# Linear attention moved from the prologue of a graph block into the slots of its edge loop

## The edit

Edge lists and edge attributes are loaded first, on their own, and the edge tables are made while x loads, with the two residual passes over the attributes put between the statistics. The node pass keeps no KV and no xnT in SBUF: the transposed rows go to a DRAM table. Keys are made transposed, two tiles at a time, only for their maxima. The second bfloat16 part is made by ScalarE instead of VectorE, stores go in pairs of tiles, and the loop over tiles is unrolled. The initial rows of the state table are written after the node pass. Context, fold and mix are done in the edge loop, one slot in each step: 50 "kv" slots (keys and values of one tile made again, exponentials, context of the tile before added to ctx_sum by VectorE), one "last", four "fold" and 50 "mix" slots. A slot's matmuls stand at u = 1, 2 and 3, its exponentials at u = 3, and VectorE's read at u = 4. They use the bank of the group's sums, so the first message piece waits for the read.

```diff
+        FIRST_USE = {"kv": 0, "last": NT, "fold": NT + 1, "mix": NT + 5}
+        FOLDS = 4
+        sbank = bank[6]
+        def use_of(slot):
+            return FIRST_USE[slot[0]] + slot[1]
+        def steps_of(eng, pair):
+            pair(0, ("kv", 0), ("kv", 1))
+            with eng.Fori(1, SL - 1) as i:
+                pair(i, ("kv", 2 * i), ("kv", 2 * i + 1))
+            pair(SL - 1, ("kv", NT - 2), ("kv", NT - 1))
+            pair(SL, ("last", 0), ("fold", 0))
+            pair(SL + 1, ("fold", 1), ("fold", 2))
+            pair(SL + 2, ("fold", 3), None)
+            with eng.Fori(SL + 3, 2 * SL + 2) as i:
+                pair(i, ("mix", 2 * i - 2 * SL - 6), ("mix", 2 * i - 2 * SL - 5))
+            pair(2 * SL + 2, ("mix", NT - 2), ("mix", NT - 1))
+            pair(2 * SL + 3, None, None)
+        assert 2 * SL + 4 == G // 2 - 1
...
+            sp.dma_start(nat_dst[:, :].bitcast(I32), dst.rearrange("(g e) -> g e", e=GE)).then_inc(f_nat[0], 16)
+            sp.dma_start(nat_src[:, :].bitcast(I32), src.rearrange("(g e) -> g e", e=GE)).then_inc(f_nat[2], 16)
+            sp.wait_ge(s_const, FIRST)
+            sp.dma_start(nat_next[0:G - 1, :], dst.rearrange("(g e) -> g e", e=GE)[1:G, 0:1]).then_inc(f_nat[1], 16)
+            sp.dma_start(nat_ea[:, :], edge_attr_3.rearrange("(g e) c -> g (e c)", e=GE)).then_inc(f_nat[3], 16)
+            sp.wait_ge(s_wload, WEIGHT_LOADS * 16)
             for i in range(LOADS):
                 part = slice(i * PER_LOAD, (i + 1) * PER_LOAD)
                 for rows in SPLIT:
                     sp.dma_start(X[rows, part, :], x_tiles[rows, part, :]).then_inc(s_xload[i], 16)
...
+            for q in range(NT // 2):
+                node_rows = node_table[q * PT:(q + 1) * PT, :].rearrange("(b p) c -> p b c", p=T)
+                window_rows = window_table[q * PT:(q + 1) * PT, :].rearrange("(b p) c -> p b c", p=T)
+                sp.wait_ge(s_hrow, 2 * q + 2)
+                for rows in SPLIT:
+                    sp.dma_start(node_rows[rows, :, :], hrow[rows, q % 2, :, :]).then_inc(s_hst[q % 2], 16)
+                sp.wait_ge(s_wp, 2 * q + 2)
+                sp.wait_ge(s_wb, 2 * q + 2)
+                sp.wait_ge(s_wd, 2 * q + 2)
+                for rows in SPLIT:
+                    sp.dma_start(window_rows[rows, :, :], wrow[rows, q % 2, :, :]).then_inc(f_wst[q % 2], 16)
+                sp.wait_ge(s_xnTs, 2 * q + 2)
+                sp.dma_start(xnT_table[:, :, q * PT:(q + 1) * PT], xnTs[q % 2]).then_inc(s_tab[q % 2], 16)
...
+                def step(i, par, slot, more=True):
+                    load(2 * i + par + 2, par)
+                    sp.wait_ge(f_G[par], 16 * J * i + 16 * J)
+                    load_sources(2 * i + par + 2, par)
+                    load_breaks(2 * i + par + 2, par)
+                    if more:
+                        load_places(2 * i + par + 3, 1 - par)
+                    if par and slot is not None and slot[0] in ("kv", "mix"):
+                        last_pair = isinstance(i, int) and slot[1] == NT - 1
+                        if not last_pair:
+                            fetch(slot[0], i + 1 if slot[0] == "kv" else i - SL - 2)
+                        elif slot[0] == "kv":
+                            first_mix()
+                    store(2 * i + par, par)
...
+            def node_rows(t):
+                pe.wait_ge(s_xnTs, t + 1)
+                if t >= 4:
+                    pe.wait_ge(s_hrow, t - 3)
+                for k in range(KC):
+                    mm = pe.matmul(bank[2 + t % 4][0:T, 0:HR], xnTs[t // 2 % 2][:, k, t % 2 * T:(t % 2 + 1) * T],
+                                   Wnode[:, k, :], start=(k == 0), stop=(k == KC - 1))
+                mm.then_inc(s_rows, 1)
+            def keys(q):
+                if q >= 2:
+                    pe.wait_ge(s_kr, q - 1)
+                for k in range(KC):
+                    mm = pe.matmul(bank[6 + q % 2][:, 0:PT], Wqkv[:, k, QK:2 * QK], xnTs[q % 2][:, k, :],
+                                   start=(k == 0), stop=(k == KC - 1))
+                mm.then_inc(s_kt, 1)
+            turn(0)
+            for t in range(NT):
+                if t + 1 < NT:
+                    turn(t + 1)
+                node_rows(t)
+                if t % 2:
+                    keys(t // 2)
...
+            def context():
+                return pe.matmul(sbank[:, 0:QK + 1], kx, vx, start=True, stop=True)
+            def keys_values(b, k):
+                mm = pe.matmul(sbank[0:T, 2 * QK:4 * QK], xs[:, k, b * T:(b + 1) * T], Wqkv[:, k, QK:3 * QK],
+                               start=(k == 0), stop=False)
+                if k == KC - 1:
+                    mm = pe.matmul(sbank[0:T, 2 * QK:3 * QK], ones[0:1, 0:T], nkmax[:, :], start=False, stop=True)
+                return mm
...
+            def mix_rows(b, k):
+                mm = pe.matmul(sbank[0:T, 0:D], xs[:, k, b * T:(b + 1) * T], Wmix[:, k, :], start=(k == 0), stop=False)
+                if k == KC - 1:
+                    mm = pe.matmul(sbank[0:T, 0:D], ones[0:1, 0:T], bias_row[:, :], start=False, stop=True)
+                return mm
...
+            def attend(slot, b, chunk):
+                kind, n = slot
+                if chunk == 1:
+                    pe.wait_ge(m_sr, use_of(slot) + 1)
+                    if kind == "kv" and not (isinstance(n, int) and n == 0):
+                        pe.wait_ge(m_ke, n)
+                        pe.wait_ge(m_kv, n)
+                        context()
+                    if kind == "last":
+                        pe.wait_ge(m_ke, NT)
+                        pe.wait_ge(m_kv, NT)
+                        context().then_inc(m_sw, 1)
+                if chunk == 2:
+                    if kind == "fold":
+                        fold(n).then_inc(m_sw, 1)
+                    if kind in ("kv", "mix"):
+                        pe.wait_ge(m_xl, 8 * (n - b) + 16 + (16 * SL if kind == "mix" else 0))
+                    if kind == "kv":
+                        keys_values(b, 0)
+                    if kind == "mix":
+                        mix_rows(b, 0)
+                if chunk == 3:
+                    if kind == "kv":
+                        keys_values(b, 1).then_inc(m_sw, 1)
+                    if kind == "mix":
+                        mix_rows(b, 1).then_inc(m_sw, 1)
...
-                def add_messages(gy, py, piece):
+                def add_messages(gy, py, piece, slot):
+                    if slot is not None and piece == 0:
+                        pe.wait_ge(m_sr, use_of(slot) + 2)
                     pe.wait_ge(f_v, VN * gy + piece + 1)
                     pe.wait_ge(f_M, VN * gy + piece + 1)
                     if piece == 0:
...
+                        if slot is not None and u in (1, 2, 3):
+                            if u == 1:
+                                pe.wait_ge(f_P, gy + 1)
+                            attend(slot, py, u)
...
+            def second_part(t):
+                ac.wait_ge(s_wa, t + 1)
+                ac.activation(wrow[:, t // 2 % 2, t % 2, HD:2 * HD], wres[:, t % 2, :], ACT.Copy).then_inc(s_wb, 1)
...
+            def exponentials(t):
+                ac.wait_ge(m_sw, t + 1)
+                ac.activation(kx, sbank[0:T, 2 * QK:3 * QK], ACT.Exp).then_inc(m_ke, 1)
+                ac.activation(vx[:, 0:QK], sbank[0:T, 3 * QK:4 * QK], ACT.Copy).then_inc(m_kv, 1)
...
+                        if slot is not None and slot[0] == "kv" and u == 3:
+                            exponentials(slot[1])
...
+            def third_part(t):
+                ve.wait_ge(s_wb, t + 1)
+                ve.tensor_tensor(wres[:, t % 2, :], wres[:, t % 2, :], wrow[:, t // 2 % 2, t % 2, HD:2 * HD],
+                                 ALU.subtract).then_inc(s_wc, 1)
+                ve.wait_ge(s_wc, t + 1)
+                ve.tensor_copy(wrow[:, t // 2 % 2, t % 2, 2 * HD:3 * HD], wres[:, t % 2, :]).then_inc(s_wd, 1)
+            def largest(q):
+                ve.wait_ge(s_kt, q + 1)
+                ve.tensor_reduce(kparts[:, q:q + 1], bank[6 + q % 2][:, 0:PT], AX.X, ALU.max).then_inc(s_kr, 1)
+            def rest_of(n):
+                ve.wait_ge(f_sp, n + 1)
+                ve.tensor_tensor(nat_ea[:, :].rearrange("g (e c) -> g c e", c=3),
+                                 nat_ea[:, :].rearrange("g (e c) -> g c e", c=3),
+                                 nat_part[n].rearrange("g (c e) -> g c e", c=3), ALU.subtract).then_inc(f_res, 1)
+            for part in range(LOADS):
+                ve.wait_ge(s_xload[part], 16 * SPLITS)
+                part_stats(part, part)
+                if part in (2, 5):
+                    rest_of(part // 3)
+            rsqrt_all(0)
...
+            def read_s(slot):
+                kind, n = slot
+                ve.wait_ge(m_sw, use_of(slot) + 1)
+                ve.wait_ge(m_sr, use_of(slot) + 1)
+                if kind == "kv":
+                    ve.wait_ge(m_kv, n + 1)
```

(192 more changed lines are left out.)

541 lines of the change are left out of this document (189 added, 352 removed).

## What the kernel has to compute

```python
xn = layernorm(x)                                  # (6250, 256)
# graph attention, 8 heads of 32
h = (xn @ W.T).reshape(n, H, D)
h_src, h_dst = h[src], h[dst]
enc = relu(edge_attr @ edge_W.T + edge_b).reshape(-1, H, D)
alpha = leaky(sum(h_src * a_src) + sum(h_dst * a_dst) + sum(enc * h_dst))
ex = exp(alpha - segment_max(alpha, dst)[dst])
gnn = segment_sum(h_src * (ex / segment_sum(ex, dst)[dst])[..., None], dst) + bias
# linear attention, 4 heads of 32; softmax of the keys over all nodes
q, k, v = split(xn @ W_qkv);  q = q * 32 ** -0.5;  k = softmax(k, over nodes)
mix = concat(q @ (k.T @ v)) @ W_out + b_out
x = x + gnn + mix
# expert layer: two of 8 experts, chosen from the mean row
x = x + ffn(layernorm(x))
```

## Where the time went without the edit

| what | value |
|---|---|
| time, median of 3 | 3552.43 us (3551.55 to 3554.89) |
| the profiled execution's own span | 3548.5 us |
| PE busy | 2644.7 us (75%) |
| DVE busy | 2638.5 us (74%) |
| POOL busy | 2193.8 us (62%) |
| ACT busy | 1708.3 us (48%) |
| indirect gathers, 1650 of them | 2118.7 us on POOL, 1284 ns each |
| chain that ended last | PE 40%, DVE 33%, issue 14%, ACT 7% |
| DMA | 401.53 MB, mean 113 GB/s |

### Profiler output for the unedited kernel

The page is one execution under the profiler, slowest core; times in us unless marked ns, Lnnn a source line. Parts: engine busy times, 40 slices in busy tenths (PEclk is TensorE's granted clock), DMA queues, the critical chain, the costliest instruction groups (busy, mean ns, idle before and its releaser), DMA issues.

```text
span 3548.5 us, 60939 instructions
## 1 busy us (share of the span) xinstructions
PE 2644.7 (75%) x10478; PEld 1697.3 (48%) x10478; DVE 2638.5 (74%) x5850; ACT 1708.3 (48%) x4267; POOL 2193.8 (62%) x1786
## 2 busy tenths in 40 slices
PE   3775477777777777777777777777777777179998
PEld 2564244444444444444444444444444444178887
DVE  6846588888888888888888888888888888634445
ACT  1322455555555555555555555555555555034443
POOL 1101578888888888888888888888888887300000
PEclk9967577787787778778777877877787787559999
DMA  5351455555555555555555555555555554300000
GB/s 128 117 148 40 124 128 135 131 128 133 134 128 130 136 131 128 134 133 129 130 135 131 128 133 134 128 131 135 131 128 134 134 127 119 80 24 18 17 17 20
DMA packets 402690, 401.53 MB, mean 113 GB/s; under 512 B 204278, under 2 KB 335937, under 8 KB 402229
## 3 DMA queue, kind: packets, MB, share of 16 engines
q0 software_dynamic: 211200, 226.32, 26.2%
q1 hardware_dynamic: 191469, 174.98, 18.8%
HBM read 348.04 MB, written 50.44 MB: 112 GB/s over the span
## 4 chain that ended last, share of the span: by engine, by line
PE 40%; DVE 33%; issue 14%; ACT 7%; DVEq 2%; DMA 2%; SPq 1%; ACTq 0%; POOL 0%; POOLq 0%
PE bank L1007 18%; DVE early L1524 8%; DVE shared L1597 7%; ACT early L1177 6%; DVE early L1518 4%; PE encP L968 4%; PE hdP L1089 2%; PE bank L1089 2%; PE encP L1078 2%; PE bank L1010 2%; PE hdP L1078 2%; PE bank L999 2%; DVE early L1582 1%; PE encP L910 1%; DVE early L1556 1%
## 5 line engine op out<-in xcount | busy, mean ns | idle before, releaser
L767 POOL DMA_INDIRECT shared<-node_table,src_g x1650 | 2118.7, 1284 | 543.4 <-issue 528.0
L1007 PE MATMUL bank<-shared 125*128 125x264 f32 x3300 | 988.4, 449 | 139.2 <-DVE shared L1597 138.9
L1518 DVE TENSOR_TENSOR early<-early,hdP 125x528 f32<-125x528 f32 x880 | 585.5, 665 | 360.0 <-ACT early L1177 359.2
L1007 PEld LDWEIGHTS bank<-shared 125*128 125x128 f32 x3300 | 679.1, 217 | 343.7 <-DVE shared L1597 230.2
L1177 ACT ACTIVATE early<-encP 125x528 f32<-125x528 f32 x880 | 506.2, 575 | 675.1 <-PE encP L968 673.5
L1524 DVE TENSOR_REDUCE early<-early 125x16 f32<-125x528 f32 x880 | 581.4, 661 | 0.0
L968 PE MATMUL encP<-WencP,xnT 21*125 21x264 bf16 x1650 | 450.0, 356 | 126.7 <-ACT early L1177 59.5
L1184 ACT ACTIVATE shared<-iota_w,xnT 125x128 f32<-125x128 f32 x1650 | 533.9, 388 | 0.0
L1597 DVE TENSOR_TENSOR shared<-shared 125x768 f32<-125x768 f32 x550 | 521.0, 948 | 0.5 <-ACT shared L1202 0.5
L972 PE MATMUL hdP<-xnT,MT_mem 126*125 126x264 bf16 x1650 | 454.2, 360 | 0.0
L968 PEld LDWEIGHTS encP<-WencP,xnT 21*125 21x125 bf16 x1650 | 189.7, 158 | 393.4 <-issue 213.2
(11 more groups left out here) (296 smaller groups left out, 3080.5 us busy)
## 6 DMA issues: line engine op xcount, KB each, us to landing
xnT<-loc_table SPq DMA_DIRECT2D x110, 461.4 KB
xnT<-window_table SPq DMA_DIRECT2D x550, 65.0 KB
shared<-node_table,src_g POOLq DMA_INDIRECT x1650
state_table<-early SPq DMA_DIRECT2D x110, 132.0 KB, 2.6
window_table<-early SPq DMA_DIRECT2D x50, 173.2 KB
early<-break_table SPq DMA_DIRECT2D x110, 62.5 KB
state_table<-MT_mem SPq DMA_DIRECT2D x1, 6188.0 KB
node_table<-early SPq DMA_DIRECT2D x50, 119.0 KB
```

What stands on the lines that cost most here:

```text
L767: po.indirect_dma_start(out=Gr[:, par, j, :], out_offset=None, in_=node_table, in_offset=bass.IndirectOffsetOnAxis(ap=src_g[:, par, j:j + ...
L1007: mm = pe.matmul(sums[:, 0:HD], M[:, py, j, :], Gr[:, py, j, 0:HD], start=(j == 0), stop=False)
L1518: ve.tensor_tensor(pr[:, u % 2, 0:count, :], er[:, u % 2, 0:count, :], hdP[0:T, 2 * (u % 2):2 * (u % 2) + count, 0:HD], ALU.mult).then_inc ...
```

## A guess before measuring

PE was to limit the node pass, and a chain through DVE and ACT the edge loop. 3552 - 170 (front) + 60 (slots) - 60 (clock) = 3382 us; predicted 3380 us, range 3240 to 3480 us.

## On the chip

About level: a run takes 0.27% more time than it did.

The changed kernel takes 3562.9 us (median of 15 runs, 3556.18 to 3569.86) against 3552.43 us for the kernel before, measured beside it. The ratio is 1.0027 with a 95% interval of 1.0019 to 1.0035: slower by about 10 us, where 172 us less were forecast.

What follows compares the result with a forecast made beforehand.

Steps and rivals of the forecast that it cites:

- 170 us less in the prologue: Before the edge loop: the first gather moves from about 385 to about 215 us, minus 170 us.
- The front: Start of kernel: 22 us of DVE table steps, 27 of statistics, 15 of residuals, plus setup, end near 90 us.
- The node pass: Before the edge loop: PE becomes the limit at about 2.1 us a tile; with stores 2.4 us, 120 us in all.
- Behind the node pass: Between node pass and edge loop: the first gather is issued at about 215 us.
- The slots' work: Edge loop: PE, DVE and ACT work in 100 of 110 steps costs 0.6 us a step, plus 60 us.
- The clock: Edge loop: slots partly fill PE's idle stretch, raising the granted clock; 0.6 us a step back as mean, minus 60 us.
- The tail: After the edge loop, from 3100 us: stays as it was.
- The strongest way to the other side: Slots wholly on the chain at low clock, 2.3 us a step or more; front saves 130; near 3650 us; slower 0.05.

## Review

### Why the prediction was wrong

The forecast was 3380 us, from 170 us less in the prologue and a loop in which the slots' work and a better clock cancel; measured were 3562.9 us, against 3552.4 us before. The main cause of the miss, and of the kernel ending where it began: the prologue gave back only 56 us, because the node pass became a chain through one store's turn, and the slots cost the edge loop 55 us, where they had been forecast at nothing net. Of the 112 us by which the first gather came later than forecast (326.8 against 215 us), 74 lie in the node pass, 33 behind it and 5 ahead of it. With the store issued first the kernel took 3490.0 us (ratio to before 0.9827), so that order alone is worth about 73 us. With the slots' work left out it took 3495.8 us, so they cost about 67 us in the whole, 55 of them between the loop's first and last group and 9 ahead of the first. Either one taken away makes the kernel faster than before.

- **The front, right, in part by luck.** Edge tables, statistics and setup were to end near 90 us, as a sum of VectorE's work. The first node matmul started at 94.7 us, but VectorE was busy for only 64.5 of the first 94 us, and 27.2 us of the chain there are the issue of one weight load on ScalarE's queue, which the forecast did not name.
- **The node pass, wrong: 120 us forecast, 194 us measured from the first node matmul to the last.** This is the main failed step. The sum priced a tile by each engine's work (PE 2.1 us) and the stores by their bytes. No engine and no bandwidth bound the pass: over its whole 198 us PE was busy for 131 us, VectorE for 77 us and the DMA engines for 0.38 of the time. The transposed rows lie in two buffers, each free again only when its store has landed. In SyncE's program this store stood behind the window rows, and these waited for the third bfloat16 part. ScalarE stages the next pair's first tile ahead of the last tile's row copy, which closes the loop and leaves the two buffers no overlap: staging, 1.7 us of matmuls, copy, 1.1 us of VectorE, issues, 3.0 us of landing, 8.0 us for two tiles. ScalarE waited 106.8 us for these stores. With the same store issued first it waited 2.9 us and the pass took 123 us. That is near the forecast's 120 us, but not its proof: PE, forecast as the limit, was busy for 90 of 126 us there.
  The Trainium skill ("DMA: Bandwidth & Descriptors", section "Anatomy of one DMA — SWDGE (gpsimd) path") says that the DMA engines themselves do not wait on semaphores: any wait happens on the issuing sequencer before dispatch. The section is on DMAs that GpSimd issues; for these, which SyncE issues, the traces agree: a store whose rows had been ready for 10.8 us stood behind waits that had nothing to do with it, and its place alone made 73 us.
- **Behind the node pass, left out.** The forecast let the first gather follow within a few us, at 215 us. It came at 326.8 us, 38 us after the last node matmuls began: SyncE stood for 18.1 us in issuing the initial state rows (0.6 us for a store of 6.2 MB, 17.5 us for one of 0.7 MB right behind it) and for 6.8 us in two more loads before it could fetch what the loop starts with. With both stores moved ahead of the node pass as well, the stretch shrank from 40 to 14 us, but the pass ended 17 us later, and the kernel gained about 7 us more (3482.3 us). At least by this move, most of this term was not free to take.
- **The slots' work, near in size.** 0.6 us a step was forecast for the work alone. The loop went from 23.83 to 24.37 us, and without slots it took 23.87 us: 0.50 us for the slots, their effect on the clock included. With VectorE's and ScalarE's part of the slots alone a step took 24.24 us, with their matmuls alone 24.14 us (one run each), so both parts cost in the mean. They do not cost everywhere: in 24 late steps with mix slots the matmuls alone took 23.92 us a step, no more than without slots, and VectorE's addition alone 24.39 us (one trace of each).
- **The clock, wrong: the second failed step.** The forecast set 60 us of relief against the slots: matmuls in PE's idle stretch were to keep the granted clock up. PE's busy share in the middle of the loop is 0.84 with slots and 0.77 without, and the mean clock 0.76 and 0.77: no relief at all. (Before the change it was 0.79 at a busy share of 0.76.) With VectorE's and ScalarE's part alone it was 0.75. A weighted-sum matmul takes 0.25 us at 2.4 GHz and 0.50 us at 1.2 GHz (six in 3.01 us, twelve in 2.94 us, in the chains of waits), so where the clock falls matters. Most steps after the change vary from 24.0 to 25.4 us in a pattern over six or seven steps, while before, and in most steps without slots, they took 23.9 us. How much of the 0.50 us is the slots' own work on the chain, and how much the clock's new place, these runs do not part in the mean.
- **The tail, nearly right.** It was to stay and grew by 5.0 us. The loads of gamma and beta, 125 KB each, now stand ahead of the first state rows, whose landing took 7.1 us in the chain where it had taken 4.5 us. The tail is 522.3 us without slots, so the slots are not what lengthened it. No run moved the loads back, so that cause is argued.
- **The strongest way to the other side** was put at 3650 us, with slots at 2.3 us a step and 130 us saved in front, and its side had a chance of 0.05. It had the two right terms, but 2.3 us a step was too much for the loop (0.50 measured) and 130 us too much for the front (56).

### What to carry to other kernels

Before a stage is priced by its busiest engine, draw the turn of each buffer: who frees it, what that store's issue stands behind on its queue, and how long landing takes. The turn divided by the buffers that really overlap is a bound of its own. Issue first what frees a buffer soonest, and let nothing with a later wait stand ahead of it.
Work hidden in another loop's idle engine is paid for on whichever engines it also touches. Price it per step and multiply by the steps before comparing it with what it removes, and take no credit for a higher clock unless a run at that load has shown one.
When a run leaves work out, look for what the cut has added (here a table load in every second step) before its time is believed.

### What the runs showed of the hardware

- The mean granted clock of a stretch can't be told from TensorE's busy share. In the node pass it was 1.00 at 39.1 of 50 us busy before the change, 0.71 at 34.9 of 50 us with the stalls, and 0.94 at 36.7 of 50 us with the store issued first. In the middle of the edge loop it was 0.79 at a busy share of 0.76 before the change, 0.77 at 0.77 without slots, and only 0.76 at 0.84 with them.
- A DMA's issue can hold its engine for long when a large one stands right ahead of it: the store of 6.2 MB was issued in 0.6 us, and the one of 0.7 MB behind it held SyncE for 17.5 us. Ahead of the node pass, where the DMA engines had been busy for 0.97 of the last 16 us and not for 0.51 of the last 9, the same two took 1.1 and 38.4 us. ScalarE's queue stood for 27.2 us in issuing a 1 KB weight load at 3.7 us, while the edge lists were loading; what held it there was not tested.
- Leaving out the first pair ahead of a loop brought 49 table loads of 1283 ns into 500 to 3000 us, worth about 50 us: without slots the kernel took 3545.25 us in its one run with these loads, and 3495.76 us (median) with a pair ahead of the loop and none of them.
